# A spiking-FFN kernel on eight cores: later and tighter preparation in blocks 2 to 4, an earlier first transpose, and four half tiles of the last pass moved behind the loop

## What was changed

- **Beginning.** The identity gets a semaphore of its own (`li`); TensorE's first transposes wait for it alone and no longer for the small constants and their casts. The store of block 1 goes out four groups later.
- **Blocks 2 to 4.** Preparation of blocks 4 to 15 starts at slot 82, every 7 slots (66, every 9); the store of the token-major copy goes out at offset 4, that of the transposed copy stays at 9. Wk loads start at 82 (86), q scores at 118 every 4 slots (112, every 5), and what follows the scores comes 11 slots earlier. The 20 first comparisons of y are spread over 30 slots (20), in another order of tiles.
- **End.** Half tiles 56 to 59 leave the last block; with 60 to 63 they run behind the loop. These eight get their bias row as a ninth matmul in PSUM instead of a VectorE addition. For tiles 30 and 31 the five comparisons are made apart (three on VectorE, two on GpSimd), summed by identity matmuls on TensorE, and SiLU reads the sum from PSUM by halves. GpSimd adds x for tiles 28 to 30; tile 31 is added and stored by halves.

The diff, without most unchanged lines:

```diff
 def prep_slot(m):
-    return 66 + 9 * (m - 4)
+    return 82 + 7 * (m - 4)
...
 def final_slot(k):
...
-    return 497 + 2 * (k - 56) if k < 60 else 506 + 2 * (k - 60)
+    return 900 + k
...
-WK0 = 86
-QSC0 = 112
-SQ0 = 192
+WK0 = 82
+QSC0 = 118
+SQ0 = QSC0 + 63
...
-STORE_AT = {prep_slot(m) + 9: m for m in range(4, NB)}
+XT_STORE_AT = {prep_slot(m) + 4: m for m in range(4, NB)}
+XN_STORE_AT = {prep_slot(m) + 9: m for m in range(4, NB)}
...
+FIRST_ORDER = (2, 3, 0, 1)
+SPIKE1_AT = {G0 + 2 + i + i // 2: i for i in range(20)}
+CNT1_AT = {G0 + 4 + (5 * p + 4) * 3 // 2: p for p in range(4)}
...
-QSC_AT = {QSC0 + 5 * m: m for m in range(NB)}
+QSC_AT = {QSC0 + 4 * m: m for m in range(NB)}
...
-FINAL_AT = {final_slot(k): k for k in range(62)}
-SILU_AT = {final_slot(2 * t) - (2 if t < 28 else 3): t for t in range(30)}
...
-DMA_SEMS = (["lc", "x0", "x1", "x2", "x3"] + [f"w{i}" for i in range(NSTG)]
+FINAL_AT = {final_slot(k): k for k in range(56)}
+SILU_AT = {final_slot(2 * t) - 2: t for t in range(28)}
+SILU_AT |= {NG - 8: 28, NG - 4: 29}
...
+DMA_SEMS = (["li", "lc", "x0", "x1", "x2", "x3"] + [f"w{i}" for i in range(NSTG)]
...
-            + ["st_cnt0", "st_cnt1", "xf0", "xf1", "cr0", "cr1", "lx0", "lx1", "so0", "so1"])
+            + ["st_cnt0", "st_cnt1", "xf0", "xf1", "cr0", "cr1", "lx0", "lx1", "so0", "so1", "sot"])
...
-            "fmm", "fsum", "fsilu", "fmul", "fadd"]
+            "crow", "lmul", "ind_d", "ind_p", "csum", "tsilu", "tmul", "tadd_d", "tadd_p", "fmm", "fsum", "fsilu", "fmul", "fadd"]
...
 def counts(names):
...
+        CROW2 = XNF[0:1, 0:1024]
...
+        def ind(t, k):
+            i = 5 * (t - 30) + k
+            return AB1[:, i * 1024:(i + 1) * 1024]
...
-                    sp.dma_start(I128[:], I128_d.ap()).then_inc(sem["lc"], 16)
+                    sp.dma_start(I128[:], I128_d.ap()).then_inc(sem["li"], 16)
...
+            for nh in range(2):
+                sp.wait_ge(sem["tadd_p"], 1)
+                sp.dma_start(out_d[30 * 128:31 * 128, nh * 512:(nh + 1) * 512],
+                             x_slot(30)[:, nh * 512:(nh + 1) * 512]).then_inc(sem["sot"], 16)
+            for nh in range(2):
+                sp.wait_ge(sem["tadd_d"], nh + 1)
+                sp.dma_start(out_d[31 * 128:32 * 128, nh * 512:(nh + 1) * 512],
+                             x_slot(31)[:, nh * 512:(nh + 1) * 512]).then_inc(sem["sot"], 16)
+            sp.wait_ge(sem["sot"], 64)
...
         def load_final(sp, t):
...
-                sp.wait_ge(sem[f"st_cnt{t % 2}"], 16 * (t // 2 + 1))
+                sp.wait_ge(sem[f"st_cnt{t % 2}"], 16 * max(t // 2 + 1, 2))
...
         def pool_prog(po):
-            def prep_store(m):
-                po.wait_ge(sem["trev"], 4 * m + 4)
+            def xt_store(m):
...
-                    po.wait_ge(sem["st_xn"], 16 * (m - 4))
...
+            def xn_store(m):
+                po.wait_ge(sem["trev"], 4 * m + 4)
+                if m > 4:
+                    po.wait_ge(sem["st_xn"], 16 * (m - 4))
...
+            def first_cnt_store(p):
+                t = FIRST_ORDER[p]
+                po.wait_ge(sem["spk"], 5 * (p + 1))
+                po.dma_start(cnt_d[t], cnt_slot(t)).then_inc(sem[f"st_cnt{t % 2}"], 16)
...
             def cnt_store(b, t):
...
-                        po.wait_ge(sem["spk"], 20)
+                        po.wait_ge(sem["spk"], 10)
...
-                if g in STORE_AT:
-                    prep_store(STORE_AT[g])
-                if b == 2 and j in (8, 13, 18, 23):
-                    cnt_store((j - 8) // 10, (j - 8) // 5 % 2)
+                if g in XT_STORE_AT:
+                    xt_store(XT_STORE_AT[g])
+                if g in XN_STORE_AT:
+                    xn_store(XN_STORE_AT[g])
+                if g in CNT1_AT:
+                    first_cnt_store(CNT1_AT[g])
...
-                if g - 1 in FINAL_AT and FINAL_AT[g - 1] % 2 == 1 and FINAL_AT[g - 1] < 60:
+                if g - 1 in FINAL_AT and FINAL_AT[g - 1] % 2 == 1 and FINAL_AT[g - 1] < 56:
...
-            out_store(30)
-            out_store(31)
-            po.wait_ge(sem["so0"], 16 * (NT // 2))
-            po.wait_ge(sem["so1"], 16 * (NT // 2))
+            po.wait_ge(sem["relu"], NC)
+            po.wait_ge(sem["hmm"], NC)
+            for t in (30, 31):
+                po.wait_ge(sem["yev_a"], 2 * NB - 3 + t - 28)
+                po.wait_ge(sem["yev_d"], 2 * NB - 3 + t - 28)
+                for k in (3, 4):
+                    po.tensor_scalar(ind(t, k), YS[:, (t - 30) * 1024:(t - 29) * 1024], TAUS[k], None,
+                                     ALU.is_gt).then_inc(sem["ind_p"], 1)
+            for t in (28, 29):
+                po.wait_ge(sem["lmul"], 2 * (t - 27))
+                po.wait_ge(sem[f"xf{t % 2}"], 16 * (t // 2 + 1))
+                po.tensor_tensor(x_slot(t), x_slot(t), gate(t), ALU.add).then_inc(sem["fadd"], 1)
+                out_store(t)
+            po.wait_ge(sem["tmul"], 2)
+            po.wait_ge(sem["xf0"], 16 * (NT // 2))
+            po.tensor_tensor(x_slot(30), x_slot(30), gate(30), ALU.add).then_inc(sem["tadd_p"], 1)
+            po.wait_ge(sem["so0"], 16 * (NT // 2 - 1))
+            po.wait_ge(sem["so1"], 16 * (NT // 2 - 1))
...
         def pe_prog(pe):
             def transposes(m, cp):
...
+                elif k < 58:
+                    pe.wait_ge(sem["fsum"], k - 1)
...
-                    pe.wait_ge(sem["fsum"], k - 1)
+                    pe.wait_ge(sem["lmul"], k - 57)
...
-                if k % 4 == 0:
+                if k % 4 == 0 or k == 62:
...
-                              start=(c == 0), stop=(c == 7))
+                              start=(c == 0), stop=(c == 7 and k < 56))
+                if k >= 56:
+                    pe.wait_ge(sem["crow"], 1)
+                    ins = pe.matmul(bank[:], ONES[0:1, :], CROW2[:, nh * 512:(nh + 1) * 512], start=False, stop=True)
...
+            def count_sum(t):
...
+                for k in range(5):
+                    if k < 3:
+                        pe.wait_ge(sem["ind_d"], 3 * (t - 30) + k + 1)
+                    else:
+                        pe.wait_ge(sem["ind_p"], 2 * (t - 30) + k - 2)
+                    for nh in range(2):
+                        ins = pe.matmul(PS[2 * (t - 30) + nh][:], I128[:], ind(t, k)[:, nh * 512:(nh + 1) * 512],
+                                        start=(k == 0), stop=(k == 4))
+                        if k == 4:
+                            ins.then_inc(sem["csum"], 1)
...
             def bias_row():
...
-            pe.wait_ge(sem["lc"], 64)
-            pe.wait_ge(sem["bias"], 5)
+            pe.wait_ge(sem["li"], 16)
...
+                        pe.wait_ge(sem["bias"], 5)
...
+            for k in range(56, 60):
+                final(k)
...
+            count_sum(30)
+            final(60)
+            final(61)
+            count_sum(31)
...
         def act_prog(ac):
             def rstd(gt):
...
-                if j == 2:
+                if j == 6:
...
+                if g == NG - NJ + 6:
...
+                    ac.wait_ge(sem["hmm"], NC - NJ)
+                    ac.copy(CROW2, CB[0:1, :]).then_inc(sem["crow"], 1)
...
-            silu(30)
-            silu(31)
+            for t in (30, 31):
+                ac.wait_ge(sem["fadd"], t - 1)
+                for nh in range(2):
+                    ac.wait_ge(sem["csum"], 2 * (t - 30) + nh + 1)
+                    ac.activation(gate(t)[:, nh * 512:(nh + 1) * 512], PS[2 * (t - 30) + nh][:], AF.Silu,
+                                  scale=0.2).then_inc(sem["tsilu"], 1)
...
         def dve_prog(ve):
             def ln_stats(gt):
...
             def first_spike(i):
-                t, k = i // 5, i % 5
+                p, k = i // 5, i % 5
+                t = FIRST_ORDER[p]
...
-                    if t == 0:
+                    if p == 0:
...
-                    if t >= 2:
+                    if p >= 2:
...
-            ve.wait_ge(sem["lc"], 64)
+            ve.wait_ge(sem["lc"], 48)
...
-                if b == 2 and 2 <= j < 22:
-                    first_spike(j - 2)
+                if g in SPIKE1_AT:
+                    first_spike(SPIKE1_AT[g])
...
-                if g in FINAL_AT and FINAL_AT[g] < 60:
+                if g in FINAL_AT:
...
-            for i in range(6):
-                spike(NB - 1, i)
-            final_mul(60)
-            final_mul(61)
-            final_add(30)
-            for i in range(6, 10):
-                spike(NB - 1, i)
-            final_mul(62)
-            final_mul(63)
-            final_add(31)
+            ve.wait_ge(sem["hmm"], NC)
+            for t in (30, 31):
+                ve.wait_ge(sem["yev_a"], 2 * NB - 3 + t - 28)
+                ve.wait_ge(sem["yev_d"], 2 * NB - 3 + t - 28)
+                for k in range(3):
+                    ve.tensor_scalar(ind(t, k), YS[:, (t - 30) * 1024:(t - 29) * 1024], TAUS[k], None,
+                                     ALU.is_gt).then_inc(sem["ind_d"], 1)
```

(17 more changed lines are left out.)

## The computation

```python
xn = layernorm(x)
q = xn @ Wq + bq;  k = xn @ Wk + bk
qw = softmax_over_tokens((q @ Wqa + bqa) / 8)        # 16 heads
pq = sum_over_tokens(qw * q)                         # one vector
qk = k * pq
kw = softmax_over_tokens((qk @ Wka + bka) / 8)
pk = sum_over_tokens(kw * qk)
s = (pk * q) @ Wt + bt + q
h = square(relu(xn @ W_fc.T))                        # 4096 wide
y = h @ W_proj.T
# 5 steps: mem = 0.9*mem + y - (mem > 1); spike = mem > 1
f = sum(spikes) / 5
out = x + s * silu(f)
```

## Where the time went without the edit

| | |
|---|---|
| time, median of 3 (range) | 1195.12 us (1194.23 to 1197.38) |
| the profiled execution: its time / span of its slowest core | 1196.3 us / 1194.7 us |
| spans of the 8 cores | 1186.7 to 1194.7 us |
| TensorE busy (matmul) | 1104.8 us, 92% |
| VectorE, ScalarE, GpSimd busy | 53%, 25%, 11% |
| chain that ended last | TensorE 78%, DMA 13%, VectorE 3% |

### One profiled run, no edit

One profiled execution on the slowest core, in us unless ns is written; L12 is line 12 of the kernel. 1 busy time (PEld: TensorE's weight loads), 2 busy tenths in 40 slices (PEclk: granted clock), 3 DMA queues, 4 the chain that ended last, 5 costly groups with the idle time before them and its releaser, 6 DMA issues.

```text
span 1194.7 us, 23951 instructions; the slowest of 8 cores (1186.7 to 1194.7 us)
## 1 busy us (share of the span) xinstructions
PE 1104.8 (92%) x8171; PEld 708.4 (59%) x8314; DVE 638.3 (53%) x1121; ACT 301.9 (25%) x714; POOL 133.5 (11%) x166
## 2 busy tenths in 40 slices
PE   1999988879999999999999999999999999999990
PEld 1444455646666667656767766777655555556650
DVE  3561087445765444473534365432576776956635
ACT  2330032323333221212121212223322222222210
POOL 2455521220000000000000000000000000000000
PEclk9999998989999999999999999999999999999995
DMA  8999863555464425201444401210354554554020
GB/s 264 305 318 319 278 185 135 194 185 191 171 214 136 152 65 172 98 19 53 156 130 133 151 10 45 98 46 1 124 203 177 198 209 167 195 195 159 1 72 35
DMA packets 55080, 177.94 MB, mean 149 GB/s; under 512 B 6562, under 2 KB 6690, under 8 KB 54450
## 3 DMA queue, kind: packets, MB, share of 16 engines
q1 hardware_dynamic: 43666, 136.02, 35.2%
q0 software_dynamic: 10144, 36.18, 7.6%
q10 hardware_dynamic: 1152, 4.19, 0.9%
HBM read 136.00 MB, written 40.37 MB: 148 GB/s over the span
## 4 chain that ended last, share of the span: by engine, by line
PE 78%; DMA 13%; DVE 3%; issue 2%; POOL 1%; SPq 1%; ACT 0%; DVEq 0%; POOLq 0%; ACTq 0%
PE PS L503 29%; PE PS L491 29%; PE PS L636 9%; DMA AB<-Wfc 6%; PE PS L475 5%; DMA XS<-WqkT 3%; PE PS L607 2%; DMA XS<-xn_scratch 2%; DMA XS<-Wproj 1%; PE PS L530 1%; PE PS L573 1%; DMA xtm_scratch<-XT 1%; DVE CNT L904 1%; PE PS L592 1%; DVE SMF L844 1%
## 5 line engine op out<-in xcount | busy, mean ns | idle before, releaser
L491 PE MATMUL PS<-XNF,AB 128*128 128x256 bf16 x3584 | 467.2, 274 | 1.6 <-ACT RBH L816 1.6
L503 PE MATMUL PS<-AB,RBH 128*128 128x512 bf16 x1685 | 442.4, 381 | 7.7 <-issue 0.9
L491 PEld LDWEIGHTS PS<-XNF,AB 128*128 128x128 bf16 x3584 | 352.2, 98 | 138.4 <-issue 4.9
L1033 DVE TENSOR_TENSOR RBH<-RBH 128x256 bf16<-128x256 f32 x448 | 191.5, 428 | 375.8 <-ACT RBH L816 370.5
L816 ACT ACTIVATE RBH<-PS 128x256 f32<-128x256 f32 x448 | 172.0, 385 | 677.3 <-PE PS L491 657.0
L503 PEld LDWEIGHTS PS<-AB,RBH 128*128 128x128 bf16 x1792 | 162.2, 98 | 138.9 <-issue 15.0
L904 DVE SCALAR_TENSOR_TENSOR CNT<-YS,CNT 128x1024 bf16<-128x1024 f32 x112 | 136.4, 1218 | 0.7
L636 PE MATMUL PS<-HR 128*128 128x512 bf16 x482 | 114.6, 379 | 1.6
L636 PEld LDWEIGHTS PS<-HR 128*128 128x128 bf16 x512 | 50.1, 98 | 47.2
L394 POOL DMA_DIRECT2D cnt_scratch<-CNT x26 | 14.6, 562 | 493.4 <-DVE CNT L904 479.7
L464 PE MATMUL PS<-XNF,AB 128*128 128x512 bf16 x256 | 61.3, 396 | 5.7 <-ACT RBH L801 3.1
(11 more groups left out here) (116 smaller groups left out, 604.6 us busy)
## 6 DMA issues: line engine op xcount, KB each, us to landing
X<-x SPq DMA_DIRECT2D x62, 512.0 KB, 3.7
AB<-Wfc SPq DMA_DIRECT2D x32, 512.0 KB, 14.9
out<-X POOLq DMA_DIRECT2D x32, 512.0 KB, 2.9
XS<-xn_scratch SPq DMA_DIRECT2D x24, 512.0 KB, 3.8
HR<-xn_scratch SPq DMA_DIRECT2D x16, 512.0 KB, 4.6
XNF<-xn_scratch SPq DMA_DIRECT2D x14, 512.0 KB, 5.1
cnt_scratch<-CNT POOLq DMA_DIRECT2D x26, 256.0 KB, 3.6
HR<-cnt_scratch SPq DMA_DIRECT2D x26, 256.0 KB, 4.4
```

Of the source, the lines that this page charges most:

```text
L491: ins = pe.matmul(PS[4 + j % 2][:, 0:256], fc_cols(j, c), xnf(b)[:, c * 256:(c + 1) * 256], start=(c == 0), stop=(c == 7))
L503: ins = pe.matmul(PS[2 * t + nh][:], h2[:, t * 128:(t + 1) * 128], AB2[:, j * 1024 + nh * 512:j * 1024 + (nh + 1) * 512], start=(j == 0), ...
L1033: ve.tensor_mul(h2_slot(g), rr, rr).then_inc(sem["sqr"], 1)
```

## Timing with the edit

New time over old: 1.0284, so slower.

The changed kernel takes 1230.96 us against 1195.76 us (median of four executions, three of which gave the 1195.12 us above): a ratio of 1.0284, with a 95% interval of 1.0254 to 1.0314. It is 35 us slower. Now and then the cores of one die run at a lower granted clock (here in one of the four executions of the changed kernel, 1373.2 us): the times given are medians of all executions, the ratios are of the others alone. The profiled execution's slowest core, core 0 in both kernels, has a span of 1228.4 us (before, 1194.7).

What follows compares the result with a forecast made beforehand. The prediction took TensorE to bound the loop, with small waits bounding three stretches the change touches. Gains of 1 (beginning), 10 (blocks 2 to 4) and 7.5 (end), about 18.5 us, gave 1177 us, range 1167 to 1188.

Steps and rivals of the forecast that it cites:

- 1 us from the beginning: Beginning: almost nothing, 1 us, since the last W_fc cast begins at 86.85 us because its load was late.
- 10 from blocks 2 to 4: Blocks 2 to 4: about 10 us back, of 13.4 us TensorE idle in three windows plus the lowered clock.
- 7.5 from the end: End: last store issued by 1177.5 instead of 1184.81 us, giving 7 us, perhaps 8 with a smaller last store.
- spacing 7 instead of 9 makes new, smaller waits: Blocks 2 to 4: tighter preparation brings new, smaller waits, with about 10 us still expected back; no separate size given.
- case for a slower kernel: Loads queued behind waits starve layernorm, pauses grow 10 us, the end loses 4: about 1208 us; slower has chance 0.05.
- Six half tiles out of the loop and eight behind it: End: six of 1.73 us leave, last loop matmul at about 1151.7 instead of 1162.05; eight follow, about 1.95 each.
- the time on TensorE behind the loop: End: eight half tiles and twenty summing matmuls (4.3 us) take 20 us, with some 3 us of waits, to 1175.
- the way from its issue to the end: End: last store's issue to the kernel's end stays the same, perhaps helped by a smaller last store.
- some 3 us of waits: End: TensorE's waits for VectorE behind the loop, some 3 us, until 1175.

## Review

### Why the prediction was wrong

The prediction was 1177 us, some 18 us faster: 1 us from the beginning, 10 from blocks 2 to 4, 7.5 from the end. The kernel takes 1231 us, 35 us longer than before.

**Main cause: an x load that waits two slots too early in the list of the sync queue.** The x loads for the preparation (layernorm and transposes of a later block) stand 7 slots ahead of the block's statistics. Each waits for the norm (the layernorm's scaling) of the preparation before, which lies two slots behind that one's statistics and frees the buffer. With preparations every 9 slots that norm lies in the very slot of the load; with 7 it lies two slots further on. The queue goes through its list in order, so every x load stops it until VectorE has reached that norm, and VectorE, whose squares in the same list come from TensorE's products, gets there no sooner than TensorE. The load for the next q-score stands behind. In one case followed in the trace it started 8.3 us after its buffer was free, and in all TensorE waited 32.1 us in seven waits for such loads (before, 7.4 us in three), and its granted clock from 300 to 400 us was 0.86 and 0.84 (before 1.00). With the x loads moved two slots later in the list, and nothing else, the kernel took 1193.5 us instead of 1231, and the waits fell to 9.3 us. The opposite run agrees: the kernel with the preparation at every 7 slots and all scores and Wk loads as before took 1232.6 us, with 39.9 us of these waits.

**The step that failed** was the one that took about 10 us back in blocks 2 to 4 and put the cost of the tighter spacing at little: "spacing 7 instead of 9 makes new, smaller waits". The new waits were larger, 32.1 us for q-score loads alone, and blocks 3 and 4 lost 41 us. The prediction weighed the 7 slots against the stores that need time, and not against the other constant in the code, the lead of 7 in the loads. TensorE's busy time from 160 to 200 us, where no preparation stands any more, did rise from 32.6 to 38.9 us; from 200 to 230 us it fell from 27.4 to 21.5. The prediction's case for a slower kernel named "loads, queued in order behind waits", but sized it at 10 us, looked for it at layernorm and gave slower 5 in 100.

**The rivals.** Denser traffic could have slowed the loads, and they do land later (median 6.6 us, before 4.2); but with the same bytes and the x loads moved the landing was still 5.8 us and the time was back. Scores every 4 slots are not too dense: kept, with the preparation back at 9, the kernel took 1195.1 us.

**Blocks 2 to 4 held less than the 10 us forecast, even without that wait.** With the x loads moved, blocks 2 to 4 took 211.9 us in the mean of the eight cores, before 210.9. A second wait of the same kind stood on GpSimd: a store behind a cast that waits for its Wk load, which held up ScalarE's copies and TensorE behind them (8.1 us in the changed kernel, 4.5 to 13.3 by core with the x loads moved). With Wk loads every 4 slots as well blocks 2 to 4 took 202.9 us and the kernel 1186.0 us. So some 8 of the 10 us forecast for these blocks exist, and about half of the forecast gain of the whole kernel (9.7 of 18.5 us), but only with two queue orders mended that the forecast did not see.

**The end: right in kind, its size in part by luck.** Six half tiles out of the loop and eight behind it were to give some 7 us. The loop ends 10.4 us earlier by its own length, as forecast (last block 53.2 instead of 63.6 us), but the way from there to the end is 36.6 us and not 32.5, so that the profile shows 6.3 us. The term mis-sized is the time on TensorE behind the loop: 23 us forecast with waits, 28.6 us measured (1191.61 to 1220.23). By luck most of that came back at the last store: the prediction kept the way from its issue to the end, with perhaps 1 us off, and it took 4.5 us instead of 9.4. The rows, in order of time:

```profile
1192.66 12.55 POOL L467 TENSOR_SCALAR AB<-YS 128x1024 bf16<-128x1024 f32 x4 [73.54 <-DVE YS L953]
...
1192.99 6.75 DVE L1176 TENSOR_SCALAR AB<-YS 128x1024 bf16<-128x1024 f32 x6
...
1200.48 3.57 PE L684 MATMUL PS<-HR 128*128 128x512 bf16 x8 [4.68 <-DVE XT L1183]
...
1222.97 0.94 SPq L377 DMA_DIRECT2D out<-X  x2
```

VectorE's six comparisons take 6.75 us, 0.68 us for the shortest and 1.38 for the median, where the same form took 0.69 before with GpSimd idle. GpSimd's four take 12.55 us, 3.1 each, against the 1.04 of a cast of that size; the last of them, with VectorE idle for most of it, still took 2.77. TensorE waits 4.68 us for the product behind VectorE's six (the forecast had some 3 us of waits), and its first half tile after the pause takes 3.57 us instead of 1.73: in the window from 1200 us on the granted clock is 0.78, so part of it ran at the lower level of 1.2 GHz. And a half tile with its ninth matmul came every 2.15 us (1207.34, 1209.49, 1211.64), not every 1.95. In the measured time the gain of 6 us could not be shown: with the end alone changed the kernel took 1197.8 us beside 1195.7 (0.9989 to 1.006 of it), with some 7 us more in blocks 2 to 4 (218.4 us in the mean of the eight cores, before 210.9), whose cause stays open.

On the comparisons, the Trainium skill, "SBUF — State Buffer", section "SBUF: two separate sides", states that VectorE and GpSimd share a pair of ports which one holds for a whole instruction while the other is blocked, if VectorE runs in a two-port mode or reads two operands from SBUF. The trace agrees in part: four of VectorE's six comparisons beside GpSimd's are longer (1.24 to 1.51 us against 0.69), but none waits out a whole GpSimd comparison, and one of 0.68 us lies wholly within GpSimd's first of 3.07 us. No run here took GpSimd's part away.

**The beginning: next to nothing, as forecast, for a reason that holds.** The forecast was 1 us, since the last W_fc cast waits for its load however early TensorE starts. TensorE's first transpose came at 13.44 us instead of 22.19, but the last W_fc cast ended at 86.69 us, before at 87.89. TensorE now stopped 10.4 us for casts (before 1.8 us), at a granted clock of 0.83 from 40 to 60 us and 0.91 from 60 to 100 (0.91 and 1.00 before), and the products with W_proj began at 95.6 to 99.5 us on the eight cores, before at 94.4 to 98.9. The end of block 1 came at 151.9 us in their mean, before at 150.5, so in these profiles the beginning rather lost 1 us than gained it. That the stops caused the lower clock and the later start was not tried apart.

### What to carry to other kernels

When work is respaced in lists that engines go through in order, write down beside each period the lead at which its loads stand, and the place of the event that each waits for. If the event comes later in the list of slots than the wait, everything behind that wait in the same queue is late too, also loads that have nothing to do with it. Look at the waits of the queue that starts the loads, not only at those of the compute engines.

A period should be changed together with its leads: here one constant, 7 to 5, was worth some 37 us.

### What the runs showed of the hardware

- GpSimd's comparison of 128x1024 fp32 with a constant, written as bf16, took 3.07 to 3.39 us beside VectorE's work and 2.77 us with VectorE idle for most of it, some three times its cast of the same size (1.04 us).
- From the last store's issue to the end of the span it took 9.4 us before, with 512 KB from GpSimd's queue (issue 1184.81 to 1185.34, end 1194.7), and 4.5 us after, with halves of 256 KB from the sync queue (issue ends at 1223.91, end 1228.4).
- Blocks 5 to 14 repeat to a tenth of a microsecond between the cores looked at (for block 13, 93.6 us on each of four cores in the kernel before); what differs between these cores lies ahead of the end of block 4 (359.3 to 366.1 us in the kernel before).
